# The end of a fused convolution layer: pointwise parts of 16 patches with both halves side by side

## The chip, the cores and the metric

One program runs on all 8 cores of one Trainium2 chip, and every core works on its own 4 of the 32 images. The time is that of the slowest core in microseconds. TensorE (PE) is the matrix engine, VectorE (DVE), ScalarE (ACT) and GpSimd (POOL) work on elements, and SyncE (SP) issues the transfers. SBUF is the memory on the core, PSUM the matrix engine's output memory, used here as 8 banks of 512 floats for each of 128 partitions. All data is float32.

## What is computed

Four residual layers run one after another on x of shape (32, 192, 64, 64); only the first is changed:

```python
x = x + _L0_conv_ref(_gn(x), dw_w, pw_w, gamma, beta)   # layer 0
# _L0_conv_ref:
h = relu(x)
y = conv_general_dilated(h, dw_w, padding 2, dilation 2, feature_group_count=192)
z = einsum('nchw,oc->nohw', y, pw_w)
mean, var = z over (n, h, w), all 32 images
return (z - mean) * rsqrt(var + 1e-05) * gamma + beta
```

Mean and variance go over all images. So every core takes the depthwise convolution y of all 16 pairs of images and sums their Gram matrices; from that sum it gets the statistics of z without making z. It then makes z only for its own two pairs, scales it and adds it to x. Layer 1 (Fourier), layer 2 (a recurrence) and layer 3 (Fourier) follow.

## The kernel before, in words

`convolution_layer` writes one instruction stream for each engine, with explicit semaphore waits; each engine runs its stream in order, and the order in the code is the order on the engine. A block's end is a barrier, so the next layer starts when every engine and every transfer of this one is through.

Pairs of images are stored as 64 patches of 64 pixels for each image: the 128 partitions of `y` are pixels (image, row, column parity), its free axes are patch and channel. The core's own pairs come last and stay in `y[:, 0]` and `y[:, 1]`. When the last Gram product is made, this part begins, the **end** of the layer, which the change rewrites:

- **Statistics.** DVE scales the Gram sum (L499 to L505), PE multiplies it by the weights (L387 to L389), DVE forms products, PE sums them (L394 to L396), DVE and POOL make a scale and an offset for each output channel (`cols`, the semaphore `last` reaches 9).
- **Transposes.** z needs channels on partitions. `turn(k)` transposes 4 patches: channels 0 to 127 into the bank `turn_ps` (L405), channels 64 to 191 into `mix_ps` (L406), 8 transposes in all. ACT copies the two banks to SBUF (L323, L324).
- **Products.** `pointwise(k)` multiplies a part of 4 patches, 256 columns for each image. The 192 input channels are a full block `ab` of 128 rows and a rest `c` of 64 rows. The 384 outputs (2 images of 192 channels) are three tiles of 128: tile 0, tile 2, and tile 1, which has 64 channels of each image. PE alternates `turn(k + 1)` and `pointwise(k)` for 32 steps.
- **Combination.** DVE adds the offset to x once (L538, a whole tile of 4096 pixels), then adds scale times z to x for each step and tile (L546, 256 elements), writing with a distance of 512 bytes from element to element.
- **Group statistics of the next layer.** `see_own` runs `bn_stats` over 512 contiguous pixels (L531). Those of pair 0 stand behind the first 8 steps of pair 1, the 24 of pair 1 behind the last step.
- **Transfers.** SP loads x of the own pairs (`own_x`) and stores the result of a pair, 3 transfers of 2 MB, when all of the pair is combined. The statistics (`raw_out`) go last.

## Time and profile before

| what | value |
|---|---|
| time, median of 3 runs | 2489.32 us (2486.09 to 2494.95) |
| the profiled execution | 2491.7 us |
| its slowest core, first to last instruction | 2489.9 us (core 2) |
| all cores | 2464.4 to 2489.9 us |
| PE, DVE, ACT, POOL busy | 82%, 73%, 57%, 25% of the span |
| the end of the layer (last Gram product to the next layer's first transfer) | 852.9 to 1034.2 us, 181.3 us |

Busy shares are means over four very different layers, so the change is read from the stretch of the end alone. Times in the trace are microseconds from the start of the core's span. PEld is PE's weight load, which can overlap a running product. A float32 product stands as two records, each with its own weight load and each two passes over the columns; a transpose is one record.

### The profile page before, as it was taken

To read this page: it belongs to the slowest core of one execution; us is meant where nothing else is said; L and a number is where in the kernel's file an instruction comes from. 1 tells how busy PE (TensorE), PEld (TensorE's weight loads), DVE (VectorE), ACT (ScalarE), POOL (GpSimd) and SP (SyncE) were. 2 spreads that over 40 slices of the span, in tenths; PEclk is the share of its full clock that TensorE was granted. 3 is DMA by queue.
4 is the path that set the end of the run, shared out by engine and by line. 5 is a ranking of instruction groups with operands and counts; after the bars stand their busy time and mean duration, and the time that the engine had idled before them with its cause. 6 is when DMAs were issued, how large, how long until landed. Compare 5 with 4: busy or idle time off the path is not lost. (4 is left out here: it accounts for less than half of the span.)

```text
span 2489.9 us, 65559 instructions; the slowest of 8 cores (2464.4 to 2489.9 us)
## 1 busy us (share of the span) xinstructions
PE 2044.1 (82%) x27084; PEld 1428.1 (57%) x27084; DVE 1827.2 (73%) x3784; ACT 1423.3 (57%) x1993; POOL 617.0 (25%) x1555
## 2 busy tenths in 40 slices
PE   2899999999999999567575889888899988875766
PEld 2899999999999855367362332333332332265644
DVE  3777777777777347564756799999999998765555
ACT  3777777777777322154332576776777776535423
POOL 3777777777777200010000000000000000000000
PEclk9999999999999999788687899999999999987778
DMA  9999888888888412550314000103131305762142
GB/s 277 260 257 251 260 262 258 255 253 251 256 258 265 164 68 102 169 190 29 115 64 155 1 21 13 68 5 135 38 104 45 106 30 196 243 197 103 40 139 102
DMA packets 148984, 373.77 MB, mean 150 GB/s; under 512 B 14288, under 2 KB 27216, under 8 KB 144720
## 3 DMA queue, kind: packets, MB, share of 16 engines
q1 hardware_dynamic: 141776, 357.00, 46.0%
q10 hardware_dynamic: 6912, 12.59, 1.3%
q8 instruction: 215, 3.52, 0.6%
q14 instruction: 81, 0.66, 0.1%
HBM read 306.18 MB, written 63.36 MB: 148 GB/s over the span
## 5 line engine op out<-in xcount | busy, mean ns | idle before, releaser
L316 ACT ACTIVATE stat_y<-stat_conv_ps,stat_rstd 128x384 f32<-128x384 f32 x512 | 493.8, 970 | 211.3 <-PE stat_conv_ps L342 199.5
L342 PE MATMUL stat_conv_ps<-stat_patches,held 128*64 128x64 f32 x12288 | 495.9, 224 | 33.1 <-issue 27.3
L342 PEld LDWEIGHTS stat_conv_ps<-stat_patches,held 128*64 128x64 f32 x12288 | 473.3, 139 | 40.2 <-issue 33.9
L359 PE MATMUL stat_gram_ps<-stat_y 128*64 128x193 f32 x2048 | 420.4, 329 | 3.6 <-issue 3.2
L360 PE MATMUL stat_gram_ps<-stat_y 128*64 128x129 f32 x2048 | 371.0, 275 | 0.2
L453 DVE BATCH_NORM_STATS2 stat_raw<-stat_patches 128x6 f32<-128x192 f32 x1024 | 290.1, 346 | 29.3 <-DMA stat_patches<-patches 28.9
L295 POOL TENSOR_TENSOR stat_rstd<-stat_var,stat_half 64x4 f32<-64x4 f32 x256 | 303.9, 1187 | 18.2
L479 DVE TENSOR_SCALAR stat_patches<-stat_patches,stat_group 128x384 f32<-128x384 f32 x768 | 305.1, 454 | 0.0
L361 PE MATMUL stat_gram_ps<-stat_y 128*64 128x65 f32 x2048 | 286.5, 221 | 5.9 <-issue 5.9
L361 PEld LDWEIGHTS stat_gram_ps<-stat_y 128*64 128x64 f32 x2048 | 253.2, 137 | 7.2 <-issue 6.9
L359 PEld LDWEIGHTS stat_gram_ps<-stat_y 128*64 128x64 f32 x2048 | 240.3, 138 | 5.0 <-issue 4.5
L1793 PE MATMUL wkv_frac_ps<-wkv_past,wkv_past_diag 128*128 128x512 f32 x288 | 164.1, 653 | 61.8 <-DVE wkv_past L1900 61.6
L1900 DVE TENSOR_TENSOR_SCAN wkv_past<-wkv_own,wkv_past,wkv_gap 128x512 f32<-128x512 f32 x168 | 214.6, 1278 | 0.0
L360 PEld LDWEIGHTS stat_gram_ps<-stat_y 128*64 128x64 f32 x2048 | 201.8, 138 | 1.7 <-issue 1.7
L75 POOL TENSOR_TENSOR f_gn_rstd<-f_gn_var,f_gn_half 128x3 f32<-128x3 f32 x4 | 3.4, 852 | 727.3 <-DVE f_gn_sq L88 727.3
L464 DVE TENSOR_TENSOR stat_group<-stat_mix_ps,stat_signs 128x16 f32<-128x16 f32 x128 | 22.4, 175 | 212.5 <-PE stat_mix_ps L371 212.5
L1794 PE MATMUL wkv_frac_ps<-wkv_own,wkv_ident 128*128 128x512 f32 x288 | 153.7, 616 | 0.0
L309 ACT ACTIVATE stat_patches<-stat_patches,stat_group 128x384 f32<-128x384 f32 x256 | 147.3, 576 | 1.4 <-DVE stat_group L464 1.4
L1033 PE MATMUL f_vec_ps<-f_planes,f_conv 64*64 64x256 f32 x768 | 84.7, 552 | 75.2 <-DVE f_again L1223 50.4
L1793 PEld LDWEIGHTS wkv_frac_ps<-wkv_past,wkv_past_diag 128*128 128x128 f32 x288 | 48.5, 196 | 162.9 <-DVE wkv_past L1900 126.0
L1868 DVE TENSOR_TENSOR_SCAN wkv_top<-wkv_col,wkv_top,wkv_kvg 128x512 f32<-128x512 f32 x96 | 123.4, 1285 | 8.0 <-ACT wkv_kvg L1539 7.8
L1549 ACT ACTIVATE wkv_own<-wkv_gap,wkv_col 128x512 f32<-128x512 f32 x96 | 69.2, 721 | 85.9 <-DVE wkv_gap L1874 84.7
(330 smaller groups left out, 4232.2 us busy)
## 6 DMA issues: line engine op xcount, KB each, us to landing
stat_patches<-patches SPq DMA_DIRECT2D x512, 384.0 KB, 4.6
held<-after SPq DMA_DIRECT2D x20, 768.0 KB, 8.3
held<-after SPq DMA_DIRECT2D x5, 3072.0 KB, 13.6
f_again<-after SPq DMA_DIRECT2D x16, 768.0 KB, 5.9
after<-wkv_h ACTq DMA_DIRECT2D x48, 256.0 KB, 2.0
wkv_h_again<-after SPq DMA_DIRECT2D x14, 768.0 KB, 7.9
held<-L_toeplitz SPq DMA_DIRECT2D x1, 6144.0 KB, 24.8
held<-x SPq DMA_DIRECT2D x3, 2048.0 KB, 17.9
```

What stands on the lines that cost most here:

```text
L295: ins = pool.tensor_tensor(rstd[half_rows, d % 2, :, :], of, to_power, ALU.pow)
L309: act.activation(at, at, ACT.Relu, bias=group[:, n // 2 % 2, 0, k:k + 1]).then_inc(normalised_act, 1)
L316: act.activation(to, of, ACT.Identity, scale=deviations(s, j)).then_inc(read_act, 1)
L342: ins = pe.matmul(conv_ps[64 * image:64 * image + 64, b % BANKS, PATCHES * c:PATCHES * (c + 1)], toeplitz[:, CHUNK * (s % CHUNKS) + GROUP ...
L359: pe.matmul(bank[0:64, 0:CH + 1], here[:, 0:B3], here, start=first, stop=final, skip_group_check=True)
L360: pe.matmul(bank[64:128, B3 + 1:CH + 2], here[:, B3:2 * B3], here[:, B3:CH + 1], start=first, stop=final, skip_group_check=True)
L361: ins = pe.matmul(bank[64:128, 0:B3 + 1], here[:, 2 * B3:CH], here[:, 2 * B3:CH + 1], start=False, stop=final, skip_group_check=True)
L453: ins = dve.bn_stats(raw[:, s // 2 % 2, set_of(s, image, g), :, :].rearrange("p h c -> p (h c)"), patch_columns(s, image, g)[:, COUNTS])
L479: dve.tensor_scalar(at, at, group[:, n // 2 % 2, 0, k:k + 1], 0.0, ALU.add, ALU.max).then_inc(normalised_dve, 1)
L1793: pe.matmul(frac_ps[:, which, :], past_diag[:, t, :], past[:, d, which, :], start=True, stop=False)
L1794: pe.matmul(frac_ps[:, which, :], ident[:, :], own[:, u % 3, which, BODY[d]], start=False, stop=True)\
L1900: dve.tensor_tensor_scan(flip(d, past[:, d, which, :]), flip(d, own[:, u % 3, which, SHIFTED[d]]), flip(d, gap[:, u % 2, :]), past[:, d, w ...
```

## The change

All edits are in the end of the layer.

- A part is now 16 patches, taken as two halves of 8 patches, so a product has 512 columns. There are 8 parts (k) and 24 **units** (part, tile). For pair 0 the units run part by part, for pair 1 tile by tile (`UNITS`, tiles in the order 0, 2, 1).
- A unit's results take two banks, one for each half. Three pairs of banks rotate: conv_ps 0 and 1, conv_ps 2 and 3, both banks of gram_ps.
- The `c` rows of the first half lie on partitions 0 to 63, those of the second half on 64 to 127 (`weights_cc` holds the weights twice). The two products of 64 rows are issued one behind the other on different rows of the array, into different banks, ahead of the two products of 128 rows.
- A part has 6 turns of 4 patches each. Turns 0 to 3 are 4 transposes of `ab` each. Turns 4 and 5 alternate a transpose of 128 channels and one of 64 channels, whose output overwrites partitions 0 to 63: 8 transposes. A transpose now writes its columns into a bank with a distance of 8 floats, so that a half's columns stand in the order of image rows. Turned parts 1 to 7 lie in the room of `y` that is already transposed.
- Turns 0 to 5 stand ahead of the statistics' products on PE; later ones follow the units, three for each unit until all 48 are issued. ACT makes one copy of 512 elements for each turn: 48 copies in place of 64.
- DVE combines 512 elements in one instruction (2 for each unit, with neighbours 8 bytes apart), and runs 2 `bn_stats` of the unit before behind each unit. The offset is added on DVE for pair 0, tile by tile, and on POOL for pair 1.
- Pair 0 is stored when all its units are combined, pair 1 tile by tile.

```diff
+        SIXTEEN = 16
+        PARTS = PATCHES // SIXTEEN
+        TURNS = 6
+        ALL_TURNS = own * PARTS * TURNS
+        IN_TURN = (0, 2, 1)
+        UNITS = [(k, t) for k in range(PARTS) for t in IN_TURN] + [(k, t) for t in IN_TURN for k in range(PARTS, own * PARTS)]
+        def turned_half(k):
+            if k == 0:
+                return before_turned
+            q, part = divmod(k - 1, PARTS)
+            return y[:, q, SIXTEEN * part:SIXTEEN * (part + 1), :].rearrange("p n c -> p (n c)")
+        def turned_columns(k, kind, image):
+            return turned_half(k)[:, 1024 * kind + 512 * image:1024 * kind + 512 * image + 512]
+        def turn_bank(n):
+            return turn_ps if n % 2 == 0 else mix_ps
+        def z_bank(u, half):
+            return gram_ps[:, half, :] if u % 3 == 2 else conv_ps[:, 2 * (u % 3) + half, :]
+        def sublattice(k, t):
+            q, part = divmod(k, PARTS)
+            return own_x[q][t].rearrange("p (h a w b) -> p a b h w", a=2, w=SIDE // 2, b=2)[:, part // 2, part % 2]
...
-            load_own(1, 0)
-            for t in (1, 2):
-                sp.wait_ge(turned, -(-t * TOKENS // (PER * (CH + 1))))
-                load_own(1, t)
-            for q in range(own):
-                sp.wait_ge(combined, TILES * PARTS * (q + 1))
-                for t in range(TILES):
-                    sp.dma_start(out_rows[q, t], own_x[q][t]).then_inc(stored, 16)
+            load_own(1, IN_TURN[0])
+            for n in (1, 2):
+                sp.wait_ge(z_made, TILES * (PARTS - 2 + n))
+                load_own(1, IN_TURN[n])
+            sp.wait_ge(combined, 2 * TILES * PARTS)
+            for t in range(TILES):
+                sp.dma_start(out_rows[0, t], own_x[0][t]).then_inc(stored, 16)
+            for n, t in enumerate(IN_TURN):
+                sp.wait_ge(combined, 2 * (TILES + n + 1) * PARTS)
+                sp.dma_start(out_rows[1, t], own_x[1][t]).then_inc(stored, 16)
...
+            pool.wait_ge(last, 9)
+            for t in IN_TURN:
+                pool.wait_ge(own_in[1][t], 16)
+                pool.tensor_scalar(own_x[1][t], own_x[1][t], cols[:, 1, t:t + 1], None, ALU.add).then_inc(based_pool, 1)
...
-            for k in range(Z_STEPS):
-                act.wait_ge(turned, k + 1)
-                if k >= 2:
-                    act.wait_ge(z_made, k - 1)
-                act.activation(turned_ab[:, k % 2, :], turn_ps[:, :], ACT.Copy).then_inc(turned_read, 1)
-                act.activation(turned_bc[64:128, k % 2, :], mix_ps[64:128, :], ACT.Copy).then_inc(turned_read, 1)
+            for n in range(ALL_TURNS):
+                k, m = divmod(n, TURNS)
+                act.wait_ge(turned, n + 1)
+                to = turned_half(k)[:, 1024 * (m // 2):1024 * (m // 2 + 1)].rearrange("p (i r w) -> p i r w", i=IMAGES, r=32)
+                act.activation(to[:, :, :, 8 * (m % 2):8 * (m % 2) + 8],
+                               turn_bank(n)[:, :].rearrange("p (i r w) -> p i r w", i=IMAGES, r=32), ACT.Copy).then_inc(turned_read, 1)
...
+            def turn(n):
+                k, m = divmod(n, TURNS)
+                q, part = divmod(k, PARTS)
+                if n >= 2:
+                    pe.wait_ge(turned_read, n - 1)
+                kind, first = m // 2, 4 * (m % 2)
+                to = turn_bank(n)[:, :].rearrange("p (i r j b) -> p i b r j", i=IMAGES, r=32, j=4)
+                for j in range(4):
+                    at = SIXTEEN * part + first + j
+                    if kind < 2:
+                        ins = pe.transpose(to[:, :, :, :, j], y[:, q, at + 8 * kind, 0:P], ident)
+                    else:
+                        pe.transpose(to[:, :, :, :, j], y[:, q, at + 8, B3:CH], ident)
+                        ins = pe.transpose(to[0:64, :, :, :, j], y[:, q, at, 2 * B3:CH], ident)
+                ins.then_inc(turned, 1)
             pe.wait_ge(weights_in, 16 * len(weights))
+            pe.wait_ge(copied, DOUBLES)
+            for n in range(TURNS):
+                turn(n)
...
+            def pointwise(u, turns):
+                k, t = UNITS[u]
+                pe.wait_ge(turned_read, TURNS * (k + 1))
+                if u == 2:
+                    pe.wait_ge(tail_steps, 2)
+                if u >= 3:
+                    pe.wait_ge(combined, 2 * (u - 2))
+                if t == 1:
+                    parts_of = ((0, slice(0, 64), slice(P, CH)), (1, slice(64, 128), slice(0, B3)))
+                else:
+                    parts_of = ((t // 2, slice(0, P), slice(0, P) if t == 0 else slice(B3, CH)),)
+                for half in range(2):
+                    for image, to, cols_of in parts_of:
+                        rows = slice(64 * half, 64 * half + 64)
+                        pe.matmul(z_bank(u, half)[to], weights_cc[rows, cols_of], turned_columns(k, 2, image)[rows],
+                                  start=True, stop=False, skip_group_check=True)
+                for half in range(2):
+                    for image, to, cols_of in parts_of:
+                        ins = pe.matmul(z_bank(u, half)[to], weights_ab[:, cols_of], turned_columns(k, half, image),
+                                        start=False, stop=True, skip_group_check=True)
                 ins.then_inc(z_made, 1)
-            pe.wait_ge(copied, DOUBLES)
-            turn(0)
-            for k in range(Z_STEPS):
-                if k + 1 < Z_STEPS:
-                    turn(k + 1)
-                pointwise(k)
+                for n in turns:
+                    turn(n)
+            issued = TURNS
+            for u in range(len(UNITS)):
+                upto = min(ALL_TURNS, 8 + 3 * u)
+                if u == 0:
+                    for n in range(issued, upto):
+                        turn(n)
+                    issued = upto
+                upto = min(ALL_TURNS, 8 + 3 * (u + 1))
+                pointwise(u, range(issued, upto))
+                issued = upto
...
-            def see_own(q, j):
-                for t in range(TILES):
-                    dve.bn_stats(raw_x[:, q, t, j, :], own_x[q][t][:, 512 * j:512 * j + 512]).then_inc(own_seen, 1)
-            for k in range(Z_STEPS):
+            def see_own(u):
+                k, t = UNITS[u]
                 q, part = divmod(k, PARTS)
-                if part == 0:
-                    for t in range(TILES):
-                        dve.wait_ge(own_in[q][t], 16)
-                        dve.tensor_scalar(own_x[q][t], own_x[q][t], cols[:, 1, t:t + 1], None, ALU.add).then_inc(based, 1)
-                    dve.wait_ge(based, TILES * (q + 1))
-                dve.wait_ge(z_made, k + 1)
-                rh, rw, first = part // (PARTS // 2), part // (PARTS // 4) % 2, 2 * PER * (part % (PARTS // 4))
-                ends, middle = conv_ps[:, 2 * (k % 2), :], conv_ps[:, 2 * (k % 2) + 1, 0:256]
-                for t, z in enumerate((ends[:, 0:256], middle, ends[:, 256:512])):
-                    to = own_x[q][t].rearrange("p (h a w b) -> p a b w h", a=2, w=SIDE // 2, b=2)[:, rh, rw, first:first + 2 * PER, :]
-                    dve.scalar_tensor_tensor(out=to, in0=z.rearrange("p (w h) -> p w h", h=SIDE // 2), scalar=cols[:, 0, t:t + 1],
+                dve.wait_ge(combined, 2 * (u + 1))
+                for part_of in range(2):
+                    dve.bn_stats(raw_x[:, q, t, 2 * part + part_of, :], sublattice(k, t)[:, 16 * part_of:16 * part_of + 16, :]).then_inc(own_seen, 1)
+            for u, (k, t) in enumerate(UNITS):
+                q = k // PARTS
+                if k == 0:
+                    dve.wait_ge(own_in[0][t], 16)
+                    dve.tensor_scalar(own_x[0][t], own_x[0][t], cols[:, 1, t:t + 1], None, ALU.add).then_inc(based, 1)
+                    dve.wait_ge(based, u + 1)
+                if k == PARTS:
+                    dve.wait_ge(based_pool, IN_TURN.index(t) + 1)
+                dve.wait_ge(z_made, u + 1)
+                for part_of in range(2):
+                    to = sublattice(k, t)[:, :, 16 * part_of:16 * part_of + 16]
+                    dve.scalar_tensor_tensor(out=to, in0=z_bank(u, part_of).rearrange("p (h w) -> p h w", w=16), scalar=cols[:, 0, t:t + 1],
                                              in1=to, op0=ALU.mult, op1=ALU.add).then_inc(combined, 1)
-                if q and part < 8:
-                    if part == 0:
-                        dve.wait_ge(combined, TILES * PARTS)
-                    see_own(0, part)
-            dve.wait_ge(combined, TILES * Z_STEPS)
-            for j in range(8):
-                see_own(1, j)
+                if u:
+                    see_own(u - 1)
+            see_own(len(UNITS) - 1)
...
```

The order of PE's instructions from the last Gram product on, in the first rows of the end. Names are output<-inputs, then the output's extents (a transpose of after writes 2 images x 2 parities x 32 rows). Before, the statistics come first:

```order
L361 MATMUL stat_gram_ps<-stat_y 64x65
L387 MATMUL stat_gram_ps<-stat_patches 128x384
L388 MATMUL stat_gram_ps<-stat_patches 64x384
L389 MATMUL stat_gram_ps<-stat_patches 64x384
L394 MATMUL stat_gram_ps<-stat_patches 128x1
L395 MATMUL stat_gram_ps<-stat_patches 128x1
L396 MATMUL stat_gram_ps<-stat_ones,stat_patches 128x1
L394 MATMUL stat_gram_ps<-stat_patches 128x1
L395 MATMUL stat_gram_ps<-stat_patches 128x1
L396 MATMUL stat_gram_ps<-stat_ones,stat_patches 128x1
L394 MATMUL stat_gram_ps<-stat_patches 128x1
L395 MATMUL stat_gram_ps<-stat_patches 128x1
```

After, six turns stand ahead of them:

```order
L392 MATMUL stat_gram_ps<-stat_y 64x65
L427 MATMUL stat_turn_ps<-stat_patches,stat_y 128x2x2x32 x4
L427 MATMUL stat_mix_ps<-stat_patches,stat_y 128x2x2x32 x4
L427 MATMUL stat_turn_ps<-stat_patches,stat_y 128x2x2x32 x4
L427 MATMUL stat_mix_ps<-stat_patches,stat_y 128x2x2x32 x4
L429 MATMUL stat_turn_ps<-stat_patches,stat_y 128x2x2x32
L430 MATMUL stat_turn_ps<-stat_patches,stat_y 64x2x2x32
L429 MATMUL stat_turn_ps<-stat_patches,stat_y 128x2x2x32
L430 MATMUL stat_turn_ps<-stat_patches,stat_y 64x2x2x32
L429 MATMUL stat_turn_ps<-stat_patches,stat_y 128x2x2x32
L430 MATMUL stat_turn_ps<-stat_patches,stat_y 64x2x2x32
L429 MATMUL stat_turn_ps<-stat_patches,stat_y 128x2x2x32
```

The two transposes of L429 and L430 have different heights of output (128 and 64), so turns 4 and 5 change the kind of tile at each instruction. They and the four turns in front of them now stand between the last Gram product (L392) and the first product of the statistics.

In the middle of PE's stream, one step of before ends with the last four of 8 transposes, then 8 products of 256 columns:

```order
L405 MATMUL stat_turn_ps<-stat_patches,stat_y 128x128
L406 MATMUL stat_mix_ps<-stat_patches,stat_y 128x128
L405 MATMUL stat_turn_ps<-stat_patches,stat_y 128x128
L406 MATMUL stat_mix_ps<-stat_patches,stat_y 128x128
L419 MATMUL stat_conv_ps<-stat_patches 128x256
L420 MATMUL stat_conv_ps<-stat_patches 128x256
L419 MATMUL stat_conv_ps<-stat_patches 128x256
L420 MATMUL stat_conv_ps<-stat_patches 128x256
L423 MATMUL stat_conv_ps<-stat_patches 64x256 x2
L425 MATMUL stat_conv_ps<-stat_patches 64x256 x2
```

After, the second unit with its three turns and the third unit's products:

```order
L466 MATMUL stat_conv_ps<-stat_patches 128x512 x2
L470 MATMUL stat_conv_ps<-stat_patches 128x512 x2
L429 MATMUL stat_mix_ps<-stat_patches,stat_y 128x2x2x32
L430 MATMUL stat_mix_ps<-stat_patches,stat_y 64x2x2x32
L429 MATMUL stat_mix_ps<-stat_patches,stat_y 128x2x2x32
L430 MATMUL stat_mix_ps<-stat_patches,stat_y 64x2x2x32
L429 MATMUL stat_mix_ps<-stat_patches,stat_y 128x2x2x32
L430 MATMUL stat_mix_ps<-stat_patches,stat_y 64x2x2x32
L429 MATMUL stat_mix_ps<-stat_patches,stat_y 128x2x2x32
L430 MATMUL stat_mix_ps<-stat_patches,stat_y 64x2x2x32
L427 MATMUL stat_turn_ps<-stat_patches,stat_y 128x2x2x32 x4
L427 MATMUL stat_mix_ps<-stat_patches,stat_y 128x2x2x32 x4
```

The products now have 512 columns, and there are 4 of them (8 for tile 1, whose outputs are 64 high) between turns; the 64-row products (L466) come first.

DVE's stream at the end of the layer, before and after (L546 and L598 combine, BN_STATS is the next layer's statistics):

```order
L531 BN_STATS stat_raw_x<-stat_patches 128x6
L531 BN_STATS stat_raw_x<-stat_y 128x6 x2
L531 BN_STATS stat_raw_x<-stat_patches 128x6
L531 BN_STATS stat_raw_x<-stat_y 128x6 x2
L531 BN_STATS stat_raw_x<-stat_patches 128x6
L531 BN_STATS stat_raw_x<-stat_y 128x6 x2
```

```order
L598 SCALAR_TENSOR_TENSOR stat_y<-stat_gram_ps,stat_cols,stat_y 128x32x16 x2
L585 BN_STATS stat_raw_x<-stat_y 128x6 x2
L598 SCALAR_TENSOR_TENSOR stat_y<-stat_conv_ps,stat_cols,stat_y 128x32x16 x2
L585 BN_STATS stat_raw_x<-stat_y 128x6 x2
L598 SCALAR_TENSOR_TENSOR stat_y<-stat_conv_ps,stat_cols,stat_y 128x32x16 x2
L585 BN_STATS stat_raw_x<-stat_y 128x6 x2
L598 SCALAR_TENSOR_TENSOR stat_y<-stat_gram_ps,stat_cols,stat_y 128x32x16 x2
L585 BN_STATS stat_raw_x<-stat_y 128x6 x4
```

Before, all 24 instructions on pair 1 stand behind its last combination; after, 44 of the 48 for both pairs lie between units, and 4 remain.

## Rows read from the trace of the kernel before

**Rows 1.** Busy time by stretch: length, PE, PEld, DVE, ACT, POOL, clock, DMA share, GB/s.

```profile
853.00:863.30 10.30, 5.78 (x32) 4.11 (x32) 4.31 (x19) 0.99 (x2) 0.88 (x1) 0.90 0.60 251
863.30:877.80 14.50, 14.25 (x49) 7.72 (x50) 8.65 (x6) 2.58 (x5) 0.00 (x0) 0.60 0.00 1
877.80:942.60 64.80, 64.80 (x348) 35.01 (x348) 28.03 (x45) 17.38 (x30) 0.00 (x0) 1.00 0.18 65
```

**Rows 2.** Timeline of one step: start, duration, engine, line, [idle before it].

```profile
877.72 0.14 PEld L405 LDWEIGHTS stat_turn_ps<-stat_patches,stat_y 128*128 128x128 f32 x1 [0.39 <-issue]
...
878.55 0.30 PEld L419 LDWEIGHTS stat_conv_ps<-stat_patches 128*128 128x128 f32 x2
...
882.22 0.14 PEld L405 LDWEIGHTS stat_turn_ps<-stat_patches,stat_y 128*128 128x128 f32 x1 [0.38 <-issue]
```

**Rows 3.** Timeline of the statistics; tile kind (128*128 or 64*128) ahead of the shape.

```profile
852.95 0.36 DVE L472 TENSOR_TENSOR stat_gram_sum<-stat_gram_ps,stat_gram_sum 128x194 f32<-128x194 f32 x1 [21.77 <-PE stat_gram_ps L361]
...
854.75 0.88 PE L387 MATMUL stat_gram_ps<-stat_patches 128*128 128x384 f32 x2 [1.84 <-DVE stat_patches L505]
...
858.46 0.38 PE L395 MATMUL stat_gram_ps<-stat_patches 64*128 64x1 f32 x2
...
858.77 0.38 PE L396 MATMUL stat_gram_ps<-stat_ones,stat_patches 128*128 128x1 f32 x2
...
859.01 0.36 PE L394 MATMUL stat_gram_ps<-stat_patches 128*128 128x1 f32 x2
...
860.59 0.22 PEld L405 LDWEIGHTS stat_turn_ps<-stat_patches,stat_y 128*128 128x128 f32 x1
```

**Rows 4.** Timeline behind the last combination (SPq is SP's queue).

```profile
1014.81 0.32 SPq L253 DMA_DIRECT2D after<-stat_patches  x1
...
1029.18 0.32 SPq L255 DMA_DIRECT2D raw<-stat_raw_x  x1
...
1034.21 0.32 SPq L708 DMA_DIRECT2D f_gn_raw<-raw  x1
```

**Rows 5.** Transfers issued from 1014 to 1034 us: size, median us to landing.

```profile
after<-stat_patches SPq DMA_DIRECT2D x1, 2048.0 KB, 7.1
```

**Rows 6.** Timeline of products of 512 columns in the recurrence layer.

```profile
1745.52 1.13 PE L1793 MATMUL wkv_frac_ps<-wkv_past,wkv_past_diag 128*128 128x512 f32 x2
...
1746.48 1.02 PE L1794 MATMUL wkv_frac_ps<-wkv_own,wkv_ident 128*128 128x512 f32 x2
...
1747.34 0.59 PE L1695 MATMUL wkv_job_ps<-held,wkv_wk 128*128 128x512 f32 x1
...
1884.41 1.08 PE L1699 MATMUL wkv_job_ps<-held,wkv_wk 128*64 128x512 f32 x4
...
1885.42 1.13 PE L1695 MATMUL wkv_job_ps<-held,wkv_wv 128*128 128x512 f32 x2
...
2164.63 0.69 PE L1734 MATMUL wkv_job_ps<-wkv_h_again,wkv_wo 64*128 64x512 f32 x1
...
2165.69 1.12 PE L1695 MATMUL wkv_job_ps<-wkv_h_again,wkv_wo 128*128 128x512 f32 x2
```

**Rows 7.** Groups by line and shape: count, busy us, mean ns of one, idle before.

```profile
L546 DVE SCALAR_TENSOR_TENSOR held<-stat_conv_ps,stat_cols,held 128x256 f32<-128x256 f32 x48 | 30.0, 686 | 42.6 <-PE stat_conv_ps L425 42.6
L1223 DVE SCALAR_TENSOR_TENSOR held<-f_vec_ps,f_out_bias,held 128x256 f32<-128x256 f32 x96 | 40.6, 474 | 13.4 <-PE f_vec_ps L1033 13.3
L1947 DVE SCALAR_TENSOR_TENSOR wkv_x_again<-wkv_final_ps,wkv_col,wkv_x_again 128x512 f32<-128x512 f32 x24 | 18.0, 751 | 0.8
L323 ACT ACTIVATE stat_patches<-stat_turn_ps 128x512 f32<-128x512 f32 x32 | 19.2, 599 | 137.0 <-PE stat_mix_ps L406 137.0
L954 PE MATMUL f_act_ps<-f_mixers,f_planes 128*128 128x128 f32 x128 | 14.9, 275 | 0.0
L998 PE MATMUL f_vec_ps<-f_trans,f_half_way 128*128 128x128 f32 x128 | 15.4, 278 | 0.0
L756 POOL TENSOR_TENSOR f_saved<-f_first,f_zero 128x1024 f32<-128x1024 f32 x4 | 11.6, 2906 | 96.4 <-ACT f_first L775 96.4
```

41 lines of the change are left out of this document (8 added, 33 removed).

## Prediction

> **What bounds the end now.** I read the busy time by stretch first, then the timeline of one step, of the statistics and of the last microseconds. In the stretch from 877.8 to 942.6 us PE is busy for all 64.80 us, DVE for 28.03 and ACT for 17.38, at clock 1.00 [rows 1]. So PE's stream sets the pace there. One step takes 882.22 - 877.72 = 4.50 us, of which the 8 transposes take 878.55 - 877.72 = 0.83 us (0.11 each with the first's start) and the 8 products 3.67 us [rows 2]. 32 steps are 144 us. Ahead of them stand the statistics: the last Gram sum is read at 852.95, PE's first statistics product starts at 854.75, the first transposes at 860.59 [rows 3]. Behind them stands a tail: the last store begins at 1014.81, the small statistics transfer only at 1029.18, when DVE has run its 24 `bn_stats`, and the next layer starts at 1034.21 [rows 4]. That tail is 19.4 us. The granted clock of TensorE was 0.90 in the 10.3 us of the statistics and 0.60 in the next 14.5 us [rows 1]. At levels of 1.2 and 2.4 GHz that is (0.10 x 10.3 + 0.40 x 14.5) / 0.5 = 13.7 us at 1.2 GHz, which cost a PE that is always busy 6.8 us.
>
> **Products of 512 columns.** The recurrence layer has them in all the kinds needed [rows 6]. A product of 128x128 with no change of tile kind ahead of it takes 1747.34 - 1746.48 = 0.86 us (L1794), one behind a change 1746.48 - 1745.52 = 0.96 us (L1793). Two products of 64 rows on different halves of the array run at once: all four records of L1734 take 2165.69 - 2164.63 = 1.06 us, with a change at either side. Two column halves at once take 1885.42 - 1884.41 = 1.01 us (L1699). A unit of tile 0 or 2 is then 1.06 + 0.96 + 0.86 = 2.88 us, one of tile 1 about 1.06 + 1.01 + 0.86 = 2.93 us. I take 2.9, and 3.0 for the last 10 units, where no transposes follow and the next unit's change comes at once. 14 x 2.9 + 10 x 3.0 = 70.6 us, in place of 32 x 3.67 = 117.4 us. That is the gain.
>
> **Transposes.** Their number stays 256, but 128 of them (turns 4 and 5 of each part) now alternate between outputs of 128 and of 64 rows, so the tile kind changes at each. No row of before has an alternating transpose. The nearest are the one-column products of the statistics: L395 to L396, with a change, is 858.77 - 858.46 = 0.31 us, L396 to L394, without one, 859.01 - 858.77 = 0.24 us [rows 3]; and the 0.96 against 0.86 us above. A change so costs 0.07 to 0.10 us, and the load that otherwise hides under the stream is exposed. For a stream of 0.11 us I take 0.10 for the change and 0.06 for the load, between nothing exposed and a whole second 0.11: 0.27 us each. The bounds are 0.11 (the change is free for transposes) and 0.32 us. Turns 4 and 5 are then 8 x 0.27 = 2.16 us, the others 4 x 0.11 = 0.44 us.
>
> **The third turn waits.** Three turns follow a unit and there are two banks, so the third needs ACT's copy of the first. A copy takes 0.60 us [rows 7] and starts some 0.2 us behind the last transpose's stream; less the 0.44 us of the second turn this leaves a stall of about 0.43 us. In both patterns (turns 2, 3, 4 and 5, 0, 1) the second turn is a short one. 13 units x 0.43 = 5.6 us.
>
> **The statistics wait.** Turns 0 to 5 now stand ahead of the first product of the statistics (L387, after L439). Turns 0 to 3 go at ACT's pace (about 0.62 us each), turns 4 and 5 at 2.16: they start at 852.9 and end near 855.5 + 4.3 = 859.8, where PE could have gone on at 854.75. DVE and POOL wait for PE through this chain, so everything in it is 5.1 us late, and PE leaves it at 860.6 + 5.1 = 865.7. In return 6 of 48 turns are done; what is lost of the 5.1 us is only what those turns take beyond their later slots.
>
> **The sum.** Turns 6 and 7 end at 866.6. Then 26 short turns (11.4) and 14 long ones (30.2), stalls 5.6, units 70.6: 117.8 us, 984.4. The low clock again costs 6.8 us: 991.2. DVE's last two combinations add 0.12 + 1.4 (L1947: 751 ns for 512 elements [rows 7], the second starting about 0.09 sooner): 992.7. Then the tail: one store of 2 MB lands in 7.1 us [rows 5], while four `bn_stats` (0.6 us apart, as 24 in 14.4 us [rows 4]) and the small transfer (1034.21 - 1029.18 = 5.0 us) need about 7.8. The next layer starts at 1000.7 in place of 1034.2, **33.5 us sooner**. The profiled execution took 2491.7 us around a span of 2489.9; 2491.7 - 33.5 = 2458.2. It stands 2.4 us above the median of the runs, so by the median 2489.3 - 33.5 = 2455.8. I say 2456.
>
> **What costs nothing, and its cover.** DVE for a unit: two combinations of 0.66 and two `bn_stats` of 0.6, 2.5 us, against 2.9 to 6.4 us of PE. The price of distance shows in L546, 686 ns for 256 elements 512 bytes apart, against L1223's 474 ns for contiguous ones [rows 7]: 0.83 ns more per element. With neighbours 8 bytes apart I take L1947's rate; if the distance still costs the full 0.83 ns, a unit needs 3.35 us, the last 10 units are DVE's and the end comes some 4 us later. The three offsets on DVE (7 us) lie behind `cols` while PE makes three units into three pairs of banks. POOL's offsets: 1024 elements took 2.9 us there in the mean [rows 7], so a tile of 4096 takes about 12 us. The tightest is the last: its load starts when unit 11 is made and unit 20 needs it, 2 x 6.4 + 6 x 3.0 = 31 us later, of which 8 are the load [rows 5] and 12 the offset; if 11 us more are lost there, PE waits. ACT has 48 x 0.6 = 29 us of copies. One more load of weights (0.2 MB) lies under the last Gram products, 21.77 us in which DVE had nothing to do [rows 3].
>
> **Rival 1: the strided write of the transposes.** They now write floats 32 bytes apart in PSUM. L954 writes runs of 8 floats and takes 275 ns for 128 columns, L998 writes them without a gap and takes 278 [rows 7], so jumps as such are free; single floats are not shown. A price must show between nothing and, by the worst stride seen on another engine (L546 against L1223, 1.9 against about 1 ns for an element), about a doubling of the 0.11 us stream. Doubled: 224 x 0.107 = 24 us in the stream and some 2 ahead of the statistics, less the 5.6 us of stall that it covers: 20 us, 2476. The Trainium skill (SBUF — State Buffer, Door 1) says that "any non-contiguous PSUM access pattern significantly slows down matmuls"; by that rule this rival holds and the time would be near 2476 or above, while L954's row speaks against so general a rule. For a free write: 0.11 us for 128 columns are two cycles of 2.4 GHz for each, slack in which a slower write may hide.
>
> **Rival 2, slower.** The same place, at a higher price: the gain is gone when each of about 240 transposes costs (33.5 + 5.6) / 240 = 0.16 us more, 0.27 us in place of 0.11. At three times the stream (+0.21) it is +51 - 5.6 = 45, and the kernel ends 12 us slower, 2501. No row shows such a price on PE.
>
> **Rival 3: the change of tile kind is free for transposes.** Long turns of 0.88 us: 14 x 1.28 = 18 less, and 2.6 less ahead of the statistics: 2435. For it: nothing but that the first transpose behind other products started at once [rows 2]; against it: both pairs of rows above.
>
> **Rival 4: the clock falls again.** Units now mix 2.9 us of products with 3.5 of turns and stalls, where before PE never paused at 1.00 [rows 1]. If 30% of the 125 us run at 1.2 GHz, 19 us are lost: 2475. If the clock does not fall at the statistics at all, it is 6.8 us less, 2449.
>
> **How the numbers follow.** Forecast (2448 to 2464, with or without the fall at the statistics) 0.45; rival 1 0.19; rival 2 0.05; rival 3 0.14; rival 4 0.11; smaller costs together (DVE's distance, POOL late) 0.06, near 2465. The range 2433 to 2480 takes in the forecast, rivals 1, 3 and 4 at their values. A measurement of this kernel tells 0.3%, 7.5 us, from no change. Faster holds all but rival 2 and the bad ends of rivals 1 and 4: 0.89; no difference 0.05; slower 0.06.
>
> **What would show it.** Unit products from one L466 to the turns behind in 2.9 us; L427 transposes 0.11 us apart (0.21 would be rival 1); L429 and L430 0.27 apart (0.11 rival 3); ACT named as releaser of every third turn; the first statistics product near 859.8; DVE idle for PE between units; SP's last store followed by the next layer within 8 us. Wrong would be: transposes slower than 0.27, DVE busy through the last ten units, or a clock under 0.9 from 880 us on.

## The result, and the profile after

The changed kernel takes 2430.5 us (median; 2428.4 to 2432.7) against 2488.0 us (2486.1 to 2494.9) for the kernel before in the same comparison. The ratio is 0.976, with a 95% interval of 0.974 to 0.979: 57.5 us less, where 33.5 were forecast. The time lies 2.5 us below the lower end of the range. In some executions of a kernel one die had a lower granted clock and a longer time: the whole times and ratios here leave them out, and of `between`, whose profiled execution was one, I use cores 4 to 7, the undisturbed die.

Whole times of this kernel scatter by several us. So I read a second measure from each trace, here called the **layer's end**: from VectorE's (DVE) start on the last Gram sum (L472 before, L523 after) to DVE's first instruction of the next layer, as the median over the 8 cores. It is 179.4 us before (177.0 to 181.4) and 124.3 after (122.6 to 125.5). The 55.1 us between them are the whole gain but for what the whole times scatter. The forecast made it 147.8 us (1000.7 - 852.9).

Busy time by stretch of the profiled core after, same columns as in [rows 1]:

```profile
853.00:863.30 10.30, 8.13 (x65) 6.25 (x61) 3.14 (x11) 3.37 (x6) 0.00 (x0) 1.00 0.80 293
863.30:877.80 14.50, 14.25 (x60) 8.53 (x59) 9.76 (x11) 3.14 (x6) 11.49 (x2) 0.76 0.00 1
877.80:942.60 64.80, 61.79 (x326) 32.13 (x324) 40.35 (x54) 20.55 (x37) 14.54 (x3) 1.00 0.27 89
942.60:960.00 17.40, 17.40 (x55) 5.58 (x56) 15.13 (x24) 0.00 (x0) 8.91 (x1) 1.00 1.01 362
```

TensorE (PE) still sets the pace: 61.79 of 64.80 us, then all 17.40, while DVE has 2.3 us to spare. The low clock (the stretch at 1.2 GHz, worked out as in the prediction) is 0.24 x 14.5 / 0.5 = 7.0 us, where [rows 1] had 13.7. These are the profiled cores. Core by core, the clock was at the lower level for 13.7 us on five cores and 6.8 on three before, and for 6.8 on five and 3.4 on three after.

Timeline from the last Gram sum through turns 4 and 5 to the statistics:

```profile
853.93 0.36 DVE L523 TENSOR_TENSOR stat_gram_sum<-stat_gram_ps,stat_gram_sum 128x194 f32<-128x194 f32 x1 [21.77 <-PE stat_gram_ps L392]
...
856.68 0.27 PE L430 MATMUL stat_turn_ps<-stat_patches,stat_y 128*64 128x128 f32 x1
...
856.79 0.27 PE L429 MATMUL stat_turn_ps<-stat_patches,stat_y 128*128 128x128 f32 x1
...
856.90 0.27 PE L430 MATMUL stat_turn_ps<-stat_patches,stat_y 128*64 128x128 f32 x1
...
858.32 0.81 PE L439 MATMUL stat_gram_ps<-stat_patches 128*128 128x384 f32 x2
...
861.64 0.38 PE L446 MATMUL stat_gram_ps<-stat_patches 128*128 128x1 f32 x2 [1.72 <-DVE stat_patches L562]
```

The alternating transposes start 0.11 us apart (856.68, 856.79, 856.90), not 0.27: a long turn takes 0.88 us. The first product of the statistics starts 858.32 - 853.93 = 4.39 us behind the last Gram sum, where the forecast had 859.8 - 852.9 = 6.9 and [rows 3] 1.80.

A unit and its turns in the steady part:

```profile
884.03 1.13 PE L466 MATMUL stat_conv_ps<-stat_y,stat_patches 64*128 64x512 f32 x4
885.09 1.98 PE L470 MATMUL stat_conv_ps<-stat_y,stat_patches 128*128 128x512 f32 x4
886.91 0.27 PE L429 MATMUL stat_mix_ps<-stat_patches,stat_y 128*128 128x128 f32 x1
...
887.78 0.60 PE L427 MATMUL stat_turn_ps<-stat_patches,stat_y 128*128 128x128 f32 x4
888.63 0.65 PE L427 MATMUL stat_mix_ps<-stat_patches,stat_y 128*128 128x128 f32 x4 [0.25 <-ACT stat_y L354]
889.22 1.13 PE L466 MATMUL stat_conv_ps<-stat_y,stat_patches 64*128 64x512 f32 x4
```

Products take 886.91 - 884.03 = 2.88 us, of which the pair side by side 1.06, as forecast. The third turn starts 888.63 - 887.78 = 0.85 us behind the second, which needs 0.44: a stall of 0.41 us, released by ScalarE (ACT), where I had 0.43. It then takes 889.22 - 888.63 = 0.59 us itself, 0.15 more than a turn that did not stall. The pitch, from one unit's start to the next, is 5.19 us.

The offsets of DVE (L591) and of GpSimd (POOL, L330):

```profile
867.12 2.35 DVE L591 TENSOR_SCALAR held<-held,stat_cols 128x4096 f32<-128x4096 f32 x1
867.19 12.82 POOL L330 TENSOR_SCALAR stat_patches<-stat_patches,stat_cols 128x4096 f32<-128x4096 f32 x1 [0.69 <-DVE stat_cols L577]
...
872.87 9.28 DVE L591 TENSOR_SCALAR held<-held,stat_cols 128x4096 f32<-128x4096 f32 x1
...
884.71 2.33 DVE L591 TENSOR_SCALAR held<-held,stat_cols 128x4096 f32<-128x4096 f32 x1
```

DVE's second offset took 9.28 us, and POOL's first 12.82, where its two others took 10.62. Nothing of this was in the forecast. POOL's ends at 867.19 + 12.82 = 880.01, and DVE's 2.14 us behind that: DVE stood until POOL was done.

The tail:

```profile
969.48 1.41 DVE L598 SCALAR_TENSOR_TENSOR stat_y<-stat_gram_ps,stat_cols,stat_y 128x512 f32<-128x512 f32 x2 [0.28 <-PE stat_gram_ps L470]
970.80 2.46 DVE L585 BATCH_NORM_STATS2 stat_raw_x<-stat_y 128x6 f32<-128x512 f32 x4
970.91 0.32 SPq L281 DMA_DIRECT2D after<-stat_y  x1
973.29 0.32 SPq L283 DMA_DIRECT2D raw<-stat_raw_x  x1
978.32 0.32 SPq L755 DMA_DIRECT2D f_gn_raw<-raw  x1
```

From the last store's issue to the next layer's first transfer it is 7.4 us, where [rows 4] had 19.4 and the forecast 7.8.

### The profile page after: what moved, and what is told of

The parts are those of the page before. It is cut to its first block and busy times, and to the rows that moved or that the text cites. A ratio compares the mean times of both kernels' runs of the same rounds, so it can differ in the third digit from the quotient of the medians.

```text
span 2431.0 us, 64950 instructions; the slowest of 8 cores (2410.3 to 2431.0 us)
## 1 busy us (share of the span) xinstructions
PE 1995.4 (82%) x26828; PEld 1396.3 (57%) x26828; DVE 1801.5 (74%) x3733; ACT 1412.9 (58%) x1977; POOL 651.0 (27%) x1558
## 5 line engine op out<-in xcount | busy, mean ns | idle before, releaser
L504 DVE BATCH_NORM_STATS2 stat_raw<-stat_patches 128x6 f32<-128x192 f32 x1024 | 290.1, 346 | 29.4 <-DMA stat_patches<-patches 28.9
L392 PE MATMUL stat_gram_ps<-stat_y 128*64 128x65 f32 x2048 | 286.5, 221 | 1.9 <-issue 1.6
L392 PEld LDWEIGHTS stat_gram_ps<-stat_y 128*64 128x64 f32 x2048 | 252.8, 137 | 5.2 <-issue 4.9
L1947 DVE TENSOR_TENSOR_SCAN wkv_past<-wkv_own,wkv_past,wkv_gap 128x512 f32<-128x512 f32 x168 | 214.6, 1278 | 0.0
L1608 ACT ACTIVATE wkv_ratio<-wkv_frac_ps 128x512 f32<-128x512 f32 x96 | 57.0, 593 | 109.3 <-PE wkv_frac_ps L1841 109.3
```

What stands on the lines that cost most here:

```text
L392: ins = pe.matmul(bank[64:128, 0:B3 + 1], here[:, 2 * B3:CH], here[:, 2 * B3:CH + 1], start=False, stop=final, skip_group_check=True)
L504: ins = dve.bn_stats(raw[:, s // 2 % 2, set_of(s, image, g), :, :].rearrange("p h c -> p (h c)"), patch_columns(s, image, g)[:, COUNTS])
L1947: dve.tensor_tensor_scan(flip(d, past[:, d, which, :]), flip(d, own[:, u % 3, which, SHIFTED[d]]), flip(d, gap[:, u % 2, :]), past[:, d, w ...
```

## The experiments

Each run is the changed kernel with one edit (`all` has four), timed in five rounds beside the kernel before, `split` in three. The medians of the whole times lie between 2425 and 2468 us and intervals of their ratios are 0.4 to 1.1% wide, so where a few us matter I go by the layer's end.

| run | whole time (median), us | ratio to before (95%) | layer's end, us |
|---|---|---|---|
| before | 2488.0 | | 179.4 |
| changed | 2430.5 | 0.976 (0.974 to 0.979) | 124.3 |
| grouped | 2426.1 | 0.975 (0.972 to 0.977) | 124.4 |
| row_tiles | 2441.9 | 0.980 (0.977 to 0.983) | 137.1 |
| gapless | 2427.7 | 0.974 (0.972 to 0.977) | 124.1 |
| apart | 2467.8 | 0.990 (0.988 to 0.993) | 156.6 |
| split | 2429.5 | 0.975 (0.970 to 0.980) | 125.1 |
| turns_behind | 2427.2 | 0.973 (0.968 to 0.978) | 126.2 |
| stores_at_end | 2443.5 | 0.980 (0.974 to 0.985) | 136.5 |
| seen_at_end | 2439.9 | 0.978 (0.973 to 0.983) | 133.4 |
| pool_later | 2433.0 | 0.975 (0.970 to 0.980) | 124.3 |
| between | 2425.5 | 0.975 (0.971 to 0.980) | 119.0 |
| all | 2424.8 | 0.974 (0.970 to 0.979) | 116.8 |

### Which change of tile kind costs

**grouped**: all 128-wide transposes of a long turn, then all 64-wide ones.

```diff
                     else:
                         pe.transpose(to[:, :, :, :, j], y[:, q, at + 8, B3:CH], ident)
-                        ins = pe.transpose(to[0:64, :, :, :, j], y[:, q, at, 2 * B3:CH], ident)
+                if kind == 2:
+                    for j in range(4):
+                        ins = pe.transpose(to[0:64, :, :, :, j], y[:, q, SIXTEEN * part + first + j, 2 * B3:CH], ident)
```

> The changed kernel with the 128-wide and the 64-wide transposes of turns 4 and 5 in two groups of four instead of alternating: one change of tile kind in a turn instead of seven, the same eight transposes. Theory (a change between 128x128 and 128x64 is free for transposes, as the trace of the changed kernel has them 0.11 us apart): the time stays within 0.3% of the changed kernel's 2430.5, and a long turn stays 0.88 us. Rival (the changes cost something that the trace hides, 0.07 us each): 16 turns x 6 x 0.07 = 6.7 us faster, 2424.

124.4 against 124.3 us: seven changes of the tile's columns in a turn or one, it is the same.

**row_tiles**: the other dimension of the tile alternates.

```diff
-                        ins = pe.transpose(to[0:64, :, :, :, j], y[:, q, at, 2 * B3:CH], ident)
+                        ins = pe.transpose(to[:, 0:1, :, :, j], y[0:64, q, at, B3:CH], ident[0:64, 0:64])
```

> The changed kernel, in which the second transpose of each pair in turns 4 and 5 reads 64 channels of its partitions (64 rows of the array, 128 columns wide, half as long a stream) instead of 128 channels into 64 columns; the c channels of the first eight patches come out wrong. The tile kind then alternates in its rows (128 and 64), which is what the products that my price came from did. Theory A (a change in the number of rows is what costs, and it costs a transpose too): each pair 0.2 to 0.5 us instead of 0.22, at my forecast's 0.27 each a long turn of 2.16 us and 14 x 1.28 + 2.6 = 20 us slower, 2451. Theory B (no change of kind costs a transpose anything): pairs 0.17 to 0.22 us, within 0.3% of 2430.5 or up to 5 us faster.

Timeline of a long turn:

```profile
888.30 0.33 PE L429 MATMUL stat_turn_ps<-stat_patches,stat_y 128*128 128x128 f32 x1
888.56 0.27 PE L430 MATMUL stat_turn_ps<-stat_patches,stat_y 64*128 64x64 f32 x1
888.77 0.33 PE L429 MATMUL stat_turn_ps<-stat_patches,stat_y 128*128 128x128 f32 x1
```

A pair takes 888.77 - 888.30 = 0.47 us in place of 0.22, though one of the two streams half as long: 0.23 each, so at least 0.12 of it for the change. The layer's end is 12.8 us longer. So theory A holds in kind: a transpose does pay for a change, if the **rows** of the tile change (128 to 64). The prices from which I made the 0.27 us, in [rows 3] (64*128 to 128*128) and [rows 6] (L1734 to L1793), were both taken behind such a change of rows.

But rows against columns is not the whole of it. The kernel before also has the product L1793 of [rows 6] behind a change of columns alone (128*64 to 128*128):

```profile
1880.16 1.08 PE L1699 MATMUL wkv_job_ps<-held,wkv_wv 128*64 128x512 f32 x4
1881.16 1.12 PE L1793 MATMUL wkv_frac_ps<-wkv_past,wkv_past_diag 128*128 128x512 f32 x2
1882.13 1.02 PE L1794 MATMUL wkv_frac_ps<-wkv_own,wkv_ident 128*128 128x512 f32 x2
```

It takes 1882.13 - 1881.16 = 0.97 us, as long as behind a change of rows (0.96), where a product with no change takes 0.86. Over four cores of that trace the medians are 0.96 us behind either change and 0.86 without one. So a product of 512 columns pays 0.1 us for a change of either sort. Only from transpose to transpose was the change of columns free. Why transposes are spared it, no run here shows.

**apart**: each c product stands directly ahead of its half's ab product, so no two c products run side by side.

```diff
-                for half in range(2):
                     for image, to, cols_of in parts_of:
                         ins = pe.matmul(z_bank(u, half)[to], weights_ab[:, cols_of], turned_columns(k, half, image),
```

> The changed kernel with the 64-row c products of the two halves no longer side by side: half 0's c product, then its ab product, then half 1's, so that each c product runs alone on half of the array. Theory (they ran at the same time, and alone each takes 0.86 us and a change of tile kind): a unit takes 4 x 0.9 to 0.96 = 3.7 to 3.84 us in place of 2.9 to 3.0, 24 x 0.85 to 0.95 = 20 to 23 us slower, 2451 to 2453. Rival (side by side they share something and gain little, or the lone ones overlap with the full products around them): under 8 us slower.

```profile
906.91 1.12 PE L466 MATMUL stat_conv_ps<-stat_y,stat_patches 64*128 64x512 f32 x2
907.96 1.12 PE L469 MATMUL stat_conv_ps<-stat_y,stat_patches 128*128 128x512 f32 x2
909.02 1.12 PE L466 MATMUL stat_conv_ps<-stat_y,stat_patches 64*128 64x512 f32 x2
910.07 1.12 PE L469 MATMUL stat_conv_ps<-stat_y,stat_patches 128*128 128x512 f32 x2
```

A lone c product takes 907.96 - 906.91 = 1.05 us, as long as two side by side (885.09 - 884.03 = 1.06). A unit of tile 0 or 2 takes 4.12 us in place of 2.88, one of tile 1 4.03 in place of 2.89: 16 x 1.24 + 8 x 1.14 = 29 of the 32.3 us by which the layer's end grows. The low clock lasted longer too, 10.2 to 17.1 us on each core against 3.4 to 6.8, which costs 3.8 us more in the mean. The products' part isn't 20 to 23, since they now mostly have a change of rows on both sides, at 1.05 us where I had taken 0.9 to 0.96. The rival is out. To undo the side-by-side order gives back 32 us, over half of the change's gain.

**split**: two products of 256 columns for each of 512, those of 64 rows as well. The output of this run is not the reference's, for a reason that stays open; only its time is read.

```diff
...
-                        ins = pe.matmul(z_bank(u, half)[to], weights_ab[:, cols_of], turned_columns(k, half, image),
-                                        start=False, stop=True, skip_group_check=True)
+                        for part_of in (slice(0, 256), slice(256, 512)):
+                            ins = pe.matmul(z_bank(u, half)[to, part_of], weights_ab[:, cols_of], turned_columns(k, half, image)[:, part_of],
+                                            start=False, stop=True, skip_group_check=True)
```

> The changed kernel with every product of 512 columns issued as two of 256 columns with the same weights, one behind the other; the changes of tile kind stay as many. Theory A (a product costs what it streams, its weight load is hidden, and the gain of the units comes from working side by side and from fewer changes of kind): a unit stays at 2.9 us and the layer's end within 1.5 us of 124.3. Theory B (width itself saves something in each product): 72 more products in the units' stream at 0.05 to 0.1 us, 4 to 7 us longer.

125.1 us, 0.8 more: theory A. The width of a product is worth next to nothing in itself.

### The strided write

**gapless**: a transpose writes its 128 floats in a row.

```diff
-                to = turn_bank(n)[:, :].rearrange("p (i r j b) -> p i b r j", i=IMAGES, r=32, j=4)
+                to = turn_bank(n)[:, :].rearrange("p (j i b r) -> p i b r j", i=IMAGES, r=32, j=4)
```

> The changed kernel with its transposes written to PSUM without gaps (128 floats in a row) instead of 32 bytes apart, ScalarE's copy unchanged, so that the turned patches' columns come in another order and the output is not the reference's. Theory (the distance of 32 bytes is free for a transpose): the same time within 0.3% of 2430.5, transposes 0.11 us apart in both. Rival 1 in a weak form (a price of the distance hidden in the records' modelled ends): faster by more than 7 us.

124.1 against 124.3 us, transposes 0.11 us apart in both. A distance of 32 bytes between the floats that a transpose writes is free here.

### Placing, tail, GpSimd

**turns_behind**: the loop over turns 0 to 5 stands behind the statistics' products.

```diff
-            for n in range(TURNS):
-                turn(n)
-
             pe.wait_ge(last, 1)
...
             ins.then_inc(last, 1)
+            for n in range(TURNS):
+                turn(n)
```

> The changed kernel with turns 0 to 5 issued behind the products of the statistics instead of ahead of them; nothing else moves. Theory (placing them ahead costs the statistics' chain 2.6 to 3 us but fills TensorE and shortens the low clock): cols is ready 2.6 to 3 us sooner, the six turns (about 4 us at ScalarE's pace) come behind it at the low clock, the stretch of low clock grows again from 7 us to 12 to 14; the layer's end is 4 to 6 us longer than the 124.3 us of the changed kernel (median of the cores, from the last Gram sum to the next layer's first instruction). Rival (the order does not matter, since the products of the first units wait for neither): within 1.5 us.

The end is 1.9 us longer, between theory and rival. Windows of the profiled core (the last Gram sum is at 849.48 there):

```profile
850.00:852.00 2.00, 0.71 (x2) 0.30 (x2) 1.07 (x7) 0.00 (x0) 0.00 (x0) 1.00 0.95 328
852.00:854.00 2.00, 1.41 (x5) 0.20 (x4) 0.55 (x2) 0.00 (x0) 0.00 (x0) 0.60 1.09 360
854.00:856.00 2.00, 0.89 (x4) 0.87 (x4) 1.03 (x3) 0.00 (x0) 0.00 (x0) 0.50 0.91 295
...
860.00:862.00 2.00, 2.00 (x11) 1.76 (x9) 0.85 (x6) 1.11 (x2) 0.88 (x1) 0.50 0.00 0
862.00:864.00 2.00, 1.93 (x14) 1.55 (x13) 1.98 (x1) 1.28 (x3) 1.91 (x1) 0.84 0.00 0
```

The clock is low for 0.40 x 2 / 0.5 = 1.6 us of the second stretch, from 854 to 862, and for 0.6 us of the last: 10.2 us at the lower level on this core, whose end is 127.3 us, 2.8 longer than on the profiled core of the changed kernel with its 7.0. Half of 3.2 us, 1.6 of the 2.8, is the clock there. But this core is one of three with so long a fall: over the eight cores the low clock is 3.4 to 10.2 us with a median of 6.8, which is the changed kernel's too, and in the mean it costs 0.9 us more. On the cores that had 6.8 us in either kernel the end is 126.1 against 124.7 us. So most of the 1.9 us is not the clock. The scale and the offset, `cols`, came 2.0 us sooner as expected (DVE's first offset starts 11.4 us behind the Gram sum in the median, not 13.4), and the six turns then stood behind them. The placing gains 1.9 us, not the 4 to 6 that I expected, and the clock fell less than I expected (12 to 14 us).

**stores_at_end**: no store of pair 1 before its last combination.

```diff
             for n, t in enumerate(IN_TURN):
-                sp.wait_ge(combined, 2 * (TILES + n + 1) * PARTS)
+                if n == 0:
+                    sp.wait_ge(combined, 4 * TILES * PARTS)
```

> The changed kernel in which the three stores of the second pair all wait for the pair's last combination, as before the change. Theory (the short tail comes from the stores of single tiles): 6.3 MB behind the last combination need about 19 to 22 us instead of 7.4, so the layer's end grows by 12 to 15 us. Rival (three stores at once run at a higher rate and the small transfer with the next layer's loads hides them): under 5 us more.

```profile
964.26 0.32 SPq L282 DMA_DIRECT2D after<-stat_patches  x1
...
966.64 0.72 SPq L284 DMA_DIRECT2D raw<-stat_raw_x  x1
983.88 0.32 SPq L756 DMA_DIRECT2D f_gn_raw<-raw  x1
```

983.88 - 964.26 = 19.6 us in place of 7.4; the layer's end grows by 12.2. Theory.

**seen_at_end**: all `bn_stats` of pair 1 behind the last combination.

```diff
-                if u:
+                if u and u <= TILES * PARTS:
                     see_own(u - 1)
-            see_own(len(UNITS) - 1)
+            for u in range(TILES * PARTS, len(UNITS)):
+                see_own(u)
```

> The changed kernel in which the 24 bn_stats of the second pair's units all run behind the last combination, as before the change. Theory: 24 x 0.6 = 14.4 us and the 5 us of the small transfer behind them stand at the end instead of 7.4, so the layer's end grows by 12 us; TensorE's cadence does not change. Rival (DVE, freed of the statistics in each unit, ends its last combination sooner and takes part of it back): under 9 us more.

```profile
953.79 4.83 DVE L585 BATCH_NORM_STATS2 stat_raw_x<-stat_patches 128x6 f32<-128x512 f32 x8
...
958.54 9.58 DVE L585 BATCH_NORM_STATS2 stat_raw_x<-stat_y 128x6 f32<-128x512 f32 x16
968.15 0.32 SPq L283 DMA_DIRECT2D raw<-stat_raw_x  x1
970.61 0.32 SPq L756 DMA_DIRECT2D f_gn_raw<-raw  x1
```

14.4 us of statistics as expected, but from the small transfer's issue to the next layer it is 970.61 - 968.15 = 2.46 us, not the 978.32 - 973.29 = 5.03 of the changed kernel: 9.1 us more instead of 12. The time from issue to landing of that transfer, in the changed kernel (and in the kernel before), in `stores_at_end` and here:

```profile
raw<-stat_raw_x SPq DMA_DIRECT2D x1, 144.0 KB, 4.6
...
raw<-stat_raw_x SPq DMA_DIRECT2D x1, 144.0 KB, 16.8
...
raw<-stat_raw_x SPq DMA_DIRECT2D x1, 144.0 KB, 2.0
```

With no store under way it takes 2.0 us. Otherwise it lands 0.2 to 0.4 us behind the last store: 977.90 behind 977.58 in the changed kernel, 1033.78 behind 1033.42 before, 983.46 behind 983.21 in `stores_at_end`. So the 5 us were a wait for the store, in the kernel before as well. Either edit alone gives most of the old tail back (12.2 and 9.1 us); both parts of the change were needed for the short one.

**pool_later**: GpSimd's offsets wait for VectorE's three.

```diff
                 pool.wait_ge(own_in[1][t], 16)
+                pool.wait_ge(based, TILES)
```

> The changed kernel in which GpSimd starts its offsets of the second pair only behind VectorE's third offset, so that the two never run at once. Theory (VectorE stood still behind GpSimd's first offset, 9.28 us where 2.35 are its own time, and the three pairs of banks hid it from TensorE): all of VectorE's offsets take 2.35 us, and the layer's end stays within 1 us of 124.3. Rival (the late VectorE does cost TensorE something): 2 to 5 us shorter. Second rival: GpSimd's later offsets come too late for unit 12 or unit 20, longer by up to 10 us.

```profile
860.12 2.35 DVE L592 TENSOR_SCALAR held<-held,stat_cols 128x4096 f32<-128x4096 f32 x1
...
870.96 2.33 DVE L592 TENSOR_SCALAR held<-held,stat_cols 128x4096 f32<-128x4096 f32 x1
873.50 10.66 POOL L331 TENSOR_SCALAR stat_patches<-stat_patches,stat_cols 128x4096 f32<-128x4096 f32 x1 [14.00 <-DVE held L592]
```

Apart, each takes its own time, and the layer's end stays at 124.3: the 7 us that DVE had lost had been hidden from PE, which had three pairs of banks to fill.

### A version that goes further

**between**: the turns go between the products.

```diff
...
                 for half in range(2):
+                    if turns:
+                        turn(turns.pop(0))
                     for image, to, cols_of in parts_of:
                         ins = pe.matmul(z_bank(u, half)[to], weights_ab[:, cols_of], turned_columns(k, half, image),
...
```

> The changed kernel with two of the three turns of a unit moved between its products: one ahead of each product of ab and the third behind the last. Theory (the third turn waits for ScalarE's copy, 0.25 to 0.43 us in each of 14 units, and with a product between any two turns the copy is long done): no stall is left and the layer's end is 3.5 to 6 us shorter, 118.5 to 121. Rival (each move between a product and a turn exposes a load or a change of kind, 0.1 us at four places in 14 units): the stall is replaced by as much, within 1.5 us of 124.3.

```profile
890.33 0.66 PE L427 MATMUL stat_mix_ps<-stat_patches,stat_y 128*128 128x128 f32 x4
890.92 1.08 PE L472 MATMUL stat_gram_ps<-stat_y,stat_patches 128*64 128x512 f32 x4
891.93 0.33 PE L429 MATMUL stat_turn_ps<-stat_patches,stat_y 128*128 128x128 f32 x1
...
894.94 1.02 PE L472 MATMUL stat_conv_ps<-stat_y,stat_patches 128*128 128x512 f32 x2
895.80 0.60 PE L427 MATMUL stat_turn_ps<-stat_patches,stat_y 128*128 128x128 f32 x4
896.24 1.02 PE L472 MATMUL stat_conv_ps<-stat_y,stat_patches 128*128 128x512 f32 x2
897.10 0.60 PE L427 MATMUL stat_mix_ps<-stat_patches,stat_y 128*128 128x128 f32 x4
```

Here a turn costs its 0.44 us and a product 0.86, and no wait is left. In the units of tile 1, whose products are 128*64, the change of columns between turn and product does cost: such a turn takes 890.92 - 890.33 = 0.59 us. 119.0 us in all, 5.3 less: the 5.6 us of stalls in the prediction were real.

**all**: besides, turns 6 and 7 ahead of the last products of the statistics, combinations by halves of a unit, and GpSimd's offsets later.

```diff
...
+            for n in range(TURNS, 8):
+                turn(n)
             pe.wait_ge(last, 3)
...
-                dve.wait_ge(z_made, u + 1)
                 for part_of in range(2):
+                    dve.wait_ge(z_made, 2 * u + part_of + 1)
...
                 pool.wait_ge(own_in[1][t], 16)
+                pool.wait_ge(based, TILES)
```

> As the one before, and three things more: turns 6 and 7 go between the two groups of products of the statistics, where TensorE stands for 1.7 us; VectorE may combine the first half of a unit as soon as its products are made; GpSimd's offsets start behind VectorE's. Theory: against the changed kernel the stalls (3.5 to 6 us), the two turns (0.9) and at the very end one product (0.9) are saved, together 5 to 8 us, a layer's end of 116.5 to 119.5, 2423 us. Rival: what TensorE saves before unit 3 is lost in waiting for VectorE, which has its offsets ahead of it, and the end stays at 118.5 or above.

116.8 us, 7.5 less than the changed kernel and within the theory. Its whole time of 2424.8 us is the lowest of the table, but the intervals of the two ratios overlap, so that it beats the changed kernel is shown by the layer's end in the traces and not by the whole times.

## Why the prediction missed

The direction, the bound (PE's stream) and most terms held; the size did not. By its steps:

- **Unit products**, 2.9 us each and 3.0 for the last ten: right, 2.88, and in the last ten 2.97 for tiles 0 and 2 and 2.89 for tile 1 (starts of units at 942.95, 945.92, 948.89 and at 957.81, 960.70), 29.4 us for 30.
- **Transposes: this step failed.** I priced the alternating ones at 0.27 us; they take 0.11. That is 14 x (2.16 - 0.88) = 17.9 us behind the statistics and 6.9 - 4.4 = 2.5 ahead of them, 20.4 of the 23.4 us by which the profiled layer's end (124.4) beat the forecast (147.8). The price was taken from products, in [rows 3] and [rows 6], at places where the tile changes its rows. `row_tiles` shows nearly that price on transposes, 0.23 us each, when their rows change; `grouped` shows that a change of columns alone (128*128 to 128*64), which is what turns 4 and 5 have, costs from transpose to transpose nothing. Products pay for both (0.97 us behind a change of columns, see `row_tiles`), so the error was to carry a price of products over to transposes, and why they differ stays open. Rival 3, to which I gave 0.14, was the true case; I had no ground for it that proved to bear on it.
- **The clock**: I carried the 6.8 us over. 7.0 us at the lower level cost 3.5, so 3.3 less. `turns_behind` gives 0.9 us of that, in the mean of the cores, to the turns ahead of the statistics; why the fall is else shorter than the 13.7 us of before stays open.
- **Third turn waits**: right, 0.41 against 0.43, and 5.3 us came back when it was taken away. That a turn behind a stall itself takes 0.14 to 0.15 us more (0.59 for 0.44, 1.02 for 0.88) was not in the sum: 1.9 us for 13 of them.
- **Statistics wait**: PE's first product came 2.6 us later than before, not 5.1; that is the same price again, as turns 4 and 5 stand ahead of it.
- **Tail**: 7.4 against 7.8, close by luck in one of its parts. The last store takes 6.7 us, 7.1 in the forecast. But the 5.0 us were read as the small transfer's own time; it takes 2.0 alone and otherwise lands behind the last store, so it is the store that ends the tail in both kernels. Four `bn_stats` and 5.0 us happen to be as long as a store. (The sum also goes from 992.7 to 1000.7, where 7.8 give 1000.5.)
- **What costs nothing**: DVE's combinations take 746 to 748 ns in the mean (L598), like L1947's 751 in [rows 7], so the 8 bytes are free. DVE and POOL offsets at once were not thought of: 7 us, hidden. POOL's offset takes 10.6 us, 12 in the forecast.
- **Rivals 1 and 2** (strided write): false. `gapless` makes no difference. (By element L546 and L1223 are 2.7 and 1.9 ns, not 1.9 and 1; the 1.9 is about 1 ns plus the 0.83 of their difference.) The Trainium skill (SBUF — State Buffer, Door 1) would have a non-contiguous PSUM pattern slow matmuls significantly; for these fp32 transposes, 32 bytes apart, trace and run say otherwise, and the measurement decides.
- **Rival 4**: false, the clock is 1.00 from 877.8 to 960.

Added up: 17.9 + 2.5 + 3.3 + 0.4 + 0.6 (the last ten units) - 1.9 (the stalled turns) = 22.8 us, where 23.4 were missing. With 0.11 us for an alternating transpose the same sum had given rival 3's 2435.

## What to carry to other kernels

When a price is taken from a row elsewhere, note what sort of instruction stands there and which part of its shape changed: here a product of 512 columns paid 0.1 us for a change of the tile's rows or of its columns (0.2 with one on either side), a transpose at least 0.12 for a change of rows, and nothing when the columns changed between two transposes. Order products of 64 rows on different halves next to each other: two then cost what one does (1.06 and 1.05 us). Where short work waits for a copy between two banks, put a long product between any two pieces of it; and look at where a layer's stores and statistics end, as either one left at the end cost 9 to 12 us. A short transfer issued behind a long store of the same queue shows the store's time and not its own (4.6 and 16.8 us for 2.0).

## What was unexpected in the hardware

- DVE and POOL did not run their offsets of 128x4096 at once: each waited until the other's whole instruction was done (9.28 us for 2.35, 12.82 for 10.62), and apart both took their own time. The Trainium skill (SBUF — State Buffer, SBUF: two separate sides) has a port pair that the two share as an exclusive lock for the whole instruction; the trace agrees, with these numbers, and the rule should have been in my forecast.
- A transposed write to PSUM with 32 bytes between floats and one without gaps both went at 0.11 us for 128 columns.
- From transpose to transpose a tile of 128 and one of 64 columns could alternate at 0.11 us each, while a product of 512 columns paid 0.1 us for the same change.
- On the profiled core of `turns_behind` the granted clock fell in the stretch from 852 to 854 us, behind one in which PE was busy for 0.71 of 2.00 us, and was at 0.50 to the end of the shown stretch from 860 to 862, in which PE was busy throughout. On the eight cores of that one execution it was at the lower level for 3.4 to 10.2 us.
